# Bilinear interaction on eight cores: the later x and w loads are moved from SyncE's queue to ScalarE's, behind the first product

## The chip, the cores and the metric

The kernel runs on the 8 cores of one Trainium2 chip. All cores run the same program on their own share of the data and don't exchange anything. The metric is the device time of the slowest core in microseconds (us). Three runs of the kernel before took 125.33, 125.52 and 125.72 us; their median, 125.52 us, is the time before.

## The reference

For each row b of the batch (2048 rows) there are 32 field vectors of 64 numbers. For each of the 496 pairs of fields i < j there is a 64 x 64 weight. The result for a pair is the i-th vector times its weight, multiplied element by element by the j-th vector:

```python
i_idx, j_idx = jnp.triu_indices(nf, k=1)
v_i = feature_emb[:, i_idx, :]
v_j = feature_emb[:, j_idx, :]
proj = jnp.einsum('bpd,pde->bpe', v_i, bilinear_W)
return proj * v_j
```

All is in fp32. The output (2048 x 496 x 64) is far larger than the inputs.

## The kernel before, in words

A core takes a quarter of the rows (512) and half of the output columns of every pair (32 of 64). Its rows are four tiles of 128 (`TILES`); its pairs are eight chunks (`CHUNKS`), each with the pairs of four fields, two from the low end and two from the high end, so that all chunks have 1984 output columns. A step s is one chunk c with one tile t: `c, t = divmod(s, TILES)`, so the four tiles go by under chunk 0, then under chunk 1, and so on, 32 steps in all.

What a step does on each engine:

- TensorE transposes the step's two pairs of fields from `x_sb` into a turn bank (`turn`, L185 to L199); in the steps of chunk 0 it first waits for the tile's load (L189). ScalarE copies the turn bank to `xT` in three copies (L176 to L178).
- TensorE then makes three units of products (`products`, L201 to L214) into three PSUM slots, from `xT` and the chunk's weights `w_raw[c]`; at the first step of a chunk it waits for that chunk's load (L222). Each unit is two matmuls on the two halves of the array's rows; each signals `products_ready` of its half. Behind the first unit of a step stand the transposes for a step ahead (L225 to L227): for the next one while s < 3, for two ahead afterwards.
- VectorE multiplies each unit from PSUM with the second field's columns of `x_sb` and writes to one of 16 buffers of `stage` (L245).
- SyncE stores the finished buffer with one transfer of 992 KB (L151). It keeps two stores in flight: before it issues store s it waits until store s - 2 has landed (L149), and then for VectorE's three units (L150).

SyncE's queue also carries all loads, ahead of the stores: w0, x0, w1, x1, x2, x3, then w2 to w7 (L137 to L142). `x_sb` holds all four tiles and `w_raw` all eight chunks, so no load waits for a buffer. Transfers that one engine issues are started in the order of issue, so the first store stands behind the last load. ScalarE issues no transfer; GpSimd builds the identity for the transposes.

Of the kernel before, what the change touches and what calls it, by code (L numbers as in the profile page):

```python
# [10 lines left out]
def bilinear_interaction_kernel(  # L11
# [23 lines left out]
    TILES = B // ROWS  # L35
    DUOS = F // 2
    CHUNKS = DUOS // 2
# [4 lines left out]
    XT_STEPS = 5  # L42
    STAGES = 16
    IN_FLIGHT = 2
    FIRST_WS = 2
    W_COLS, CHUNK_COLS = w.shape[2], out.shape[2]

    def pairs_of(field):
        return F - 1 - field

    def chunk_fields(c):

        low, high = c, DUOS - 1 - c
        return [2 * low, 2 * low + 1, 2 * high, 2 * high + 1]
# [10 lines left out]
    def unit_of(c, k):  # L65

        low, high = c, DUOS - 1 - c
        if k == 2:
            spans = [(2 * high + 1 - half, 0, pairs_of(2 * high + 1 - half)) for half in range(2)]
        else:  # L70
            spans = []
            for half in range(2):
                n = pairs_of(2 * low + half)
                first = (n + 1) // 2
                spans.append((2 * low + half, 0, first) if k == 0 else (2 * low + half, first, n))
        return [(half, field, p, q) for half, (field, p, q) in enumerate(spans) if q > p]

    UNITS = 3

    def halves_through(half, s, k):  # L80

        return sum(half == h for b in range(s + 1) for j in range(UNITS if b < s else k + 1)
                   for h, _, _, _ in unit_of(b // TILES, j))
# [12 lines left out]
    x_v = x.rearrange("(t b) f d -> t b (f d)", b=ROWS)  # L96
    out_v = out.rearrange("c (t b) n -> c t b n", b=ROWS)

    with ExitStack() as ctx:  # L99
        def sb(name, shape, dt=fp32):  # L100
            return ctx.enter_context(nc.sbuf_tensor(name, shape, dt))

        def sem(name):
            return ctx.enter_context(nc.semaphore(name))

        x_sb = sb("x_sb", [ROWS, TILES, F, D])

        xT = [sb(f"xT{r}", [2 * D, 2 * ROWS]) for r in range(XT_STEPS)]
        w_raw = [sb(f"w_raw{c}", [2 * D, W_COLS]) for c in range(CHUNKS)]
# [9 lines left out]
        x_loaded = [sem(f"x_loaded{t}") for t in range(TILES)]  # L119
        w_loaded = [sem(f"w_loaded{c}") for c in range(CHUNKS)]  # L120
        turned = sem("turned")
        xT_ready = sem("xT_ready")
        products_ready = [sem(f"products_ready{half}") for half in range(2)]
# [5 lines left out]
        @block.sync  # L129
        def _(sp):  # L130
            def load_x(t):
                sp.dma_start(x_sb[:, t].rearrange("b f d -> b (f d)"), x_v[t, :, :]).then_inc(x_loaded[t], 16)  # L132

            def load_w(c):
                sp.dma_start(w_raw[c][:, :], w[c, :, :]).then_inc(w_loaded[c], 16)  # L135

            for n in range(TILES):  # L137
                if n < FIRST_WS:
                    load_w(n)
                load_x(n)  # L140
            for c in range(FIRST_WS, CHUNKS):
                load_w(c)  # L142

            for s in range(STEPS):
                c, t = divmod(s, TILES)
                if s >= IN_FLIGHT:

                    f = s - IN_FLIGHT
                    sp.wait_ge(stored[f % STAGES], 16 * (f // STAGES + 1))  # L149
                sp.wait_ge(unit_done, UNITS * (s + 1))  # L150
                sp.dma_start(out_v[c, t, :, :], stage[:, s % STAGES, :]).then_inc(stored[s % STAGES], 16)  # L151


            for s in range(STEPS - STAGES, STEPS):
                sp.wait_ge(stored[s % STAGES], 16 * (s // STAGES + 1))
# [9 lines left out]
        @block.scalar  # L165
        def _(act):

            for s in range(STEPS):
                act.wait_ge(turned, s + 1)
                if s >= XT_STEPS:  # L170

                    for half in range(2):
                        act.wait_ge(products_ready[half], halves_through(half, s - XT_STEPS, UNITS - 1))
                turn, stacked = turn_bank[s % TURN_BANKS], xT[s % XT_STEPS]

                nc.scalar.copy(stacked[:, 0:ROWS], turn[:, 0:ROWS])  # L176
                nc.scalar.copy(stacked[0:D, ROWS:2 * ROWS], turn[D:2 * D, ROWS:2 * ROWS])  # L177
                nc.scalar.copy(stacked[D:2 * D, ROWS:2 * ROWS], turn[0:D, ROWS:2 * ROWS]).then_inc(xT_ready, 1)  # L178

        @block.tensor  # L180
        def _(pe):

            pe.wait_ge(ident_ready, 1)

            def turn(s):  # L185

                c, t = divmod(s, TILES)
                if c == 0:
                    pe.wait_ge(x_loaded[t], 16)  # L189
                if s >= TURN_BANKS:  # L190

                    pe.wait_ge(xT_ready, s - TURN_BANKS + 1)
                fields = chunk_fields(c)
                for g in range(2):
                    first = fields[2 * g]
                    done = nc.tensor.transpose(turn_bank[s % TURN_BANKS][:, g * ROWS:(g + 1) * ROWS],  # L196
                                               x_sb[:, t, first:first + 2].rearrange("b m d -> b (m d)"),
                                               ident[:, :])
                done.then_inc(turned, 1)  # L199

            def products(s, k):  # L201

                c, number, stacked = s // TILES, UNITS * s + k, xT[s % XT_STEPS]
                if number >= SLOTS:

                    pe.wait_ge(unit_done, number - SLOTS + 1)
                g = 1 if k == 2 else 0
                for half, field, p, q in unit_of(c, k):
                    start = pairs_of(2 * c + half) if g else 0
                    nc.tensor.matmul(slot[number % SLOTS][:, half * BANK:half * BANK + (q - p) * E],  # L210
                                     stacked[half * D:(half + 1) * D, g * ROWS:(g + 1) * ROWS],
                                     w_raw[c][half * D:(half + 1) * D, (start + p) * E:(start + q) * E],
                                     start=True, stop=True,
                                     tile_position=(half * D, 0)).then_inc(products_ready[half], 1)  # L214

            turn(0)
            for s in range(STEPS):
                c, t = divmod(s, TILES)

                pe.wait_ge(xT_ready, s + 1)  # L220
                if t == 0:
                    pe.wait_ge(w_loaded[c], 16)  # L222
                for k in range(UNITS):
                    products(s, k)
                    if k == 0:  # L225
                        for ahead in turns_at[s]:
                            turn(ahead)  # L227

# [72 lines left out]
```

## Time and profile before

| what | value |
|---|---|
| three runs | 125.33, 125.52, 125.72 us |
| the profiled execution's own time | 125.93 us |
| its span on the slowest core (core 6) | 124.2 us |
| spans of the eight cores | 121.2 to 124.2 us |
| TensorE, VectorE, ScalarE busy on core 6 | 81.9, 79.2, 26.5 us |
| bytes moved by core 6 | 40.85 MB, mean 329 GB/s |

The span runs from the first to the last instruction on a core; the run's own time also holds what lies around it. Busy times are unions of instructions. The DMA share is the mean busy share of the core's 16 DMA engines, and GB/s is what they moved, loads and stores together. The queue of an engine that issues transfers is written with a q (SPq is SyncE's).

### The profile page before, as it was taken

Reading aid. Unit: us, or ns where it says so; the run is one execution under the profiler, and the core shown is the slowest. Engines: PE = TensorE matmul, PEld = TensorE weight load, DVE = VectorE, ACT = ScalarE, POOL = GpSimd, SP = SyncE. Lnnn points to the kernel's source line nnn. Section 1 sums busy time; section 2 is a strip of 40 time slices with the busy share of each in tenths; the row PEclk is TensorE's granted clock in tenths of the full one; section 3 lists DMA queues with packets and bytes.
Section 4 is the critical chain, followed back from the end, with each engine's and each line's share of the span. In section 5 each row is a group of like instructions: output and inputs, shape, how many; then the busy total and the mean of one; then the engine's idle time right before and its main releaser. Section 6 shows DMA issues by size and latency. Waiting matters only on the chain.

```text
span 124.2 us, 1362 instructions; the slowest of 8 cores (121.2 to 124.2 us)
## 1 busy us (share of the span) xinstructions
PE 81.9 (66%) x440; PEld 39.1 (32%) x440; DVE 79.2 (64%) x188; ACT 26.5 (21%) x97; POOL 0.7 (1%) x6
## 2 busy tenths in 40 slices
PE   0005799999999999999999999999983000000000
PEld 0002244544454445445544544454430000000000
DVE  0000449999999999999999999999998000000000
ACT  4002103352243224323422332242200000000000
POOL 2000000000000000000000000000000000000000
PEclk9999999999999999999999999999999555555555
DMA  2999999999896899999989999959998999999994
GB/s 36 278 300 328 338 322 309 311 353 436 338 368 240 368 384 338 348 355 333 363 307 366 358 348 338 355 212 409 343 350 325 353 345 361 348 350 348 353 368 179
DMA packets 6343, 40.85 MB, mean 329 GB/s; under 512 B 704, under 2 KB 704, under 8 KB 5824
## 3 DMA queue, kind: packets, MB, share of 16 engines
q1 hardware_dynamic: 6336, 40.77, 92.4%
q8 instruction: 3, 0.05, 0.3%
q14 instruction: 4, 0.03, 0.2%
HBM read 8.26 MB, written 32.51 MB: 328 GB/s over the span
## 4 chain that ended last, share of the span: by engine, by line
DVE 47%; PE 17%; DMA 10%; issue 2%; SPq 1%; DVEq 0%
DVE stage L245 47%; PE slot L210 14%; DMA x_sb<-x 10%; PE turn_bank L196 3%; SPq L135 1%; DVEq L99 0%; SPq L132 0%
## 5 line engine op out<-in xcount | busy, mean ns | idle before, releaser
L245 DVE TENSOR_TENSOR stage<-slot,x_sb 128x448 f32<-128x448 f32 (+12 forms) x188 | 79.2, 498 | 16.5 <-PE slot L210 16.3
L210 PE MATMUL slot<-w_raw,xT 64*128 64x448 f32 (+12 forms) x376 | 71.7, 494 | 1.9 <-ACT xT L178 0.9
L210 PEld LDWEIGHTS slot<-w_raw,xT 64*128 64x128 f32 x376 | 32.5, 190 | 26.4 <-issue 10.0
L176 ACT COPY xT<-turn_bank 128x128 f32<-128x128 f32 x32 | 8.5, 266 | 60.8 <-PE turn_bank L196 60.7
L196 PE MATMUL turn_bank<-ident,x_sb 128*128 128x128 f32 x64 | 14.3, 309 | 10.6 <-DMA x_sb<-x 10.6
L196 PEld LDWEIGHTS turn_bank<-ident,x_sb 128*128 128x128 f32 x64 | 6.6, 145 | 28.1 <-issue 23.4
L177 ACT COPY xT<-turn_bank 64x128 f32<-64x128 f32 x32 | 8.4, 263 | 0.4
L178 ACT COPY xT<-turn_bank 64x128 f32<-64x128 f32 x32 | 8.2, 258 | 0.4
L176 ACT ACT_TABLE_LOAD x1 | 1.3, 1283 | 0.7 <-PEq L286 0.7
L162 POOL TENSOR_SCALAR_AFFINE_SELECT ident<-ident 128x128 f32<-128x128 f32 x1 | 0.3, 294 | 0.2 <-POOL ident L160 0.2
L160 POOL MEMSET ident<- 128x128 f32 x1 | 0.2, 206 | 0.3 <-POOLq L286 0.3
L286 POOL MEMSET const-bfloat16-1.0<- 128x1 bf16 x1 | 0.1, 102 | 0.0
L286 POOL MEMSET const-uint8-127<- 128x1 uint8 x1 | 0.1, 102 | 0.0
L286 POOL MEMSET const-float32-0.0<- 128x1 f32 x1 | 0.1, 99 | 0.2 <-issue 0.2
L286 POOL MEMSET const-float32-1.0<- 128x1 f32 x1 | 0.1, 99 | 0.0
## 6 DMA issues: line engine op xcount, KB each, us to landing
out<-stage SPq DMA_DIRECT2D x32, 992.0 KB, 5.9
x_sb<-x SPq DMA_DIRECT2D x4, 1024.0 KB, 13.3
w_raw<-w SPq DMA_DIRECT2D x8, 496.0 KB, 20.0
```

The lines of the kernel that those rows point to most:

```text
L135: sp.dma_start(w_raw[c][:, :], w[c, :, :]).then_inc(w_loaded[c], 16)
L160: nc.gpsimd.memset(ident[:, :], 0.0).then_inc(ident_zero, 1)
L162: nc.gpsimd.affine_select(out=ident[:, :], in_=ident[:, :], compare_op=ALU.not_equal, fill=1.0, base=0, pattern=[[-1, ROWS]], channel_mult ...
L176: nc.scalar.copy(stacked[:, 0:ROWS], turn[:, 0:ROWS])
L177: nc.scalar.copy(stacked[0:D, ROWS:2 * ROWS], turn[D:2 * D, ROWS:2 * ROWS])
L178: nc.scalar.copy(stacked[D:2 * D, ROWS:2 * ROWS], turn[0:D, ROWS:2 * ROWS]).then_inc(xT_ready, 1)
L196: done = nc.tensor.transpose(turn_bank[s % TURN_BANKS][:, g * ROWS:(g + 1) * ROWS], x_sb[:, t, first:first + 2].rearrange("b m d -> b (m d)"),
L210: nc.tensor.matmul(slot[number % SLOTS][:, half * BANK:half * BANK + (q - p) * E], stacked[half * D:(half + 1) * D, g * ROWS:(g + 1) * ROW ...
L245: done = nc.vector.tensor_tensor(stage[:, s % STAGES, a * E:(a + q - p) * E].rearrange("b (p e) -> b p e", e=E), slot[number % SLOTS][:, h ...
L286: nc = _bacc.Bacc("TRN2", target_bir_lowering=False, num_devices=1)
```

## The change

SyncE now issues x0, w0 and x1 and then goes on to its stores. ScalarE issues the other loads: in step 0, after its three copies, it waits for the first product of half 0 and then issues x2, x3 and w1; in step 1, after its copies, it issues w2 to w7. On TensorE the transposes for the next step stand behind the third unit of products instead of the first in steps 0, 1 and 2; from step 3 on they stand behind the first unit as before.

```diff
-    FIRST_WS = 2
...
-            def load_w(c):
-                sp.dma_start(w_raw[c][:, :], w[c, :, :]).then_inc(w_loaded[c], 16)
-
-            for n in range(TILES):
-                if n < FIRST_WS:
-                    load_w(n)
-                load_x(n)
-            for c in range(FIRST_WS, CHUNKS):
-                load_w(c)
+            load_x(0)
+            sp.dma_start(w_raw[0][:, :], w[0, :, :]).then_inc(w_loaded[0], 16)
+            load_x(1)
...
                 nc.scalar.copy(stacked[D:2 * D, ROWS:2 * ROWS], turn[0:D, ROWS:2 * ROWS]).then_inc(xT_ready, 1)
+                if s == 0:
+
+                    act.wait_ge(products_ready[0], 1)
+                    for n in range(2, TILES):
+                        act.dma_start(x_sb[:, n].rearrange("b f d -> b (f d)"), x_v[n, :, :]).then_inc(x_loaded[n], 16)
+                for c in range(1, 2) if s == 0 else range(2, CHUNKS) if s == 1 else ():
+                    act.dma_start(w_raw[c][:, :], w[c, :, :]).then_inc(w_loaded[c], 16)
...
                 for k in range(UNITS):
                     products(s, k)
-                    if k == 0:
+
+                    if k == (UNITS - 1 if s < TILES - 1 else 0):
                         for ahead in turns_at[s]:
                             turn(ahead)
```

## Rows read from the trace of the kernel before

**Rows 1.** The page, core 6: GB/s in 40 slices of 3.1 us, and HBM bytes.

```profile
GB/s 36 278 300 328 338 322 309 311 353 436 338 368 240 368 384 338 348 355 333 363 307 366 358 348 338 355 212 409 343 350 325 353 345 361 348 350 348 353 368 179
...
HBM read 8.26 MB, written 32.51 MB: 328 GB/s over the span
```

**Rows 2.** The chain of waits in order of time, its last piece: start, us, what.

```profile
95.18 0.56 DVE stage L245
```

**Rows 3.** SyncE's waits in total: us, times, longest us.

```profile
SPq L151 <- DMA out<-stage: 83.5, 30, 9.4
```

**Rows 4.** Stretches of core 6; the last three columns: TensorE clock, DMA share, GB/s.

```profile
8.00:28.00 20.00, 16.38 (x68) 7.47 (x70) 11.62 (x23) 5.50 (x21) 0.00 (x0) 1.00 0.99 326
28.00:33.00 5.00, 4.93 (x30) 2.36 (x30) 4.92 (x13) 1.57 (x6) 0.00 (x0) 1.00 1.02 422
33.00:98.00 65.00, 60.61 (x346) 29.31 (x346) 62.67 (x154) 18.09 (x69) 0.00 (x0) 0.99 0.93 339
98.00:118.00 20.00, 0.00 (x0) 0.00 (x0) 0.00 (x0) 0.00 (x0) 0.00 (x0) 0.50 1.00 350
...
120.00:122.00 2.00, 0.00 (x0) 0.00 (x0) 0.00 (x0) 0.00 (x0) 0.00 (x0) 0.50 1.07 440
```

**Rows 5.** The same stretches of core 7.

```profile
8.00:28.00 20.00, 16.66 (x68) 7.42 (x70) 11.49 (x23) 5.50 (x21) 0.00 (x0) 1.00 1.00 326
28.00:33.00 5.00, 4.93 (x30) 2.36 (x30) 4.92 (x13) 1.57 (x6) 0.00 (x0) 1.00 0.97 410
33.00:98.00 65.00, 60.70 (x346) 29.40 (x346) 62.76 (x154) 18.09 (x69) 0.00 (x0) 0.99 0.96 356
98.00:118.00 20.00, 0.00 (x0) 0.00 (x0) 0.00 (x0) 0.00 (x0) 0.00 (x0) 0.50 0.99 353
```

**Rows 6.** Spans of the cores, the slowest and the fastest.

```profile
core 6: 124.2 us, clock 0.889
core 7: 121.2 us, clock 0.901
```

**Rows 7.** Stretches of core 6 at the beginning; columns as in rows 4.

```profile
2.00:8.00 6.00, 0.00 (x0) 0.00 (x0) 0.00 (x0) 0.02 (x1) 0.00 (x0) 1.00 0.91 249
8.00:10.00 2.00, 0.20 (x1) 0.23 (x2) 0.00 (x0) 0.00 (x0) 0.00 (x0) 1.00 1.01 336
10.00:12.00 2.00, 1.10 (x4) 0.57 (x5) 0.00 (x0) 0.79 (x3) 0.00 (x0) 1.00 1.02 321
```

**Rows 8.** The page, DMA issues of the loads: count, KB each, us to landing.

```profile
x_sb<-x SPq DMA_DIRECT2D x4, 1024.0 KB, 13.3
w_raw<-w SPq DMA_DIRECT2D x8, 496.0 KB, 20.0
```

**Rows 9.** Line 132 on core 6, the load of x0 alone.

```profile
L132 SPq DMA_DIRECT2D x_sb<-x x1: 421/421/421, 1.2 to 1.2; - x1
...
DMA to landing us min/median/max: 8.5/8.5/8.5
```

**Rows 10.** Timeline of core 6, 0 to 30 us: start, us, engine, line, what, idle before.

```profile
0.74 0.38 SPq L135 DMA_DIRECT2D w_raw<-w  x1
...
4.24 4.61 SPq L135 DMA_DIRECT2D w_raw<-w  x6
...
9.80 0.66 PE L196 MATMUL turn_bank<-ident,x_sb 128*128 128x128 f32 x2 [9.80 <-DMA x_sb<-x]
...
11.36 2.07 PE L210 MATMUL slot<-w_raw,xT 64*128 64x512 f32 x4 [0.90 <-ACT xT L178]
...
18.17 3.39 SPq L151 DMA_DIRECT2D out<-stage  x2
```

**Rows 11.** Timeline of SyncE's queue on core 6, the issue of one store.

```profile
40.07 0.33 SPq L151 DMA_DIRECT2D out<-stage  x1
```

**Rows 12.** Short stretches of core 6; columns as in rows 4.

```profile
2.50:3.00 0.50, 0.00 (x0) 0.00 (x0) 0.00 (x0) 0.00 (x0) 0.00 (x0) 1.00 0.81 127
...
40.50:41.00 0.50, 0.50 (x4) 0.14 (x3) 0.50 (x2) 0.00 (x0) 0.00 (x0) 1.00 0.49 206
```

## The prediction

> **What bounds the kernel now.** I began with the page's slices of DMA traffic and its HBM line [rows 1]. The reader is to see that from the second slice to the last but one the core moves 212 to 436 GB/s, mostly near 340, and that the bytes are 8.26 MB of reads and 32.51 MB of writes. Then I asked where the arithmetic ends. The chain of waits shows the last VectorE product at 95.18 us, done by 95.7 [rows 2], in a span of 124.2 us: the last 28 us are stores alone, and before that SyncE spent 83.5 us waiting for earlier stores to land [rows 3]. So the transfers set the end and the arithmetic has some 28 us to spare. Nothing on TensorE, VectorE or ScalarE matters unless it leaves the transfer engines without work.
>
> Next, what bounds the transfers. I read the stretches of core 6 [rows 4] and of its neighbour core 7 [rows 5] together, because they are the slowest and the fastest core (124.2 and 121.2 us [rows 6]) and because core 6 moves 440 GB/s from 120 to 122 us [rows 4], as core 7 is ending. That is two cores sharing one limit. From 98 to 118 us, stores alone, they move 350 + 353 = 703 GB/s together; from 33 to 98 us 339 + 356 = 695. From 8 to 28 us, almost only loads, they move 326 + 326 = 652. Between, from 28 to 33 us, when the stores that had queued up behind the loads begin, both run at over 400 (422 and 410), and this lasts no longer. So the steady rate of a core is 326 GB/s with loads and about 352 with stores, both with the transfer engines fully busy (shares of 0.99 to 1.00). The beginning is slower still: 249 GB/s from 2 to 8 us [rows 7].
>
> The bytes don't change with this edit. It can move the time only by (a) the rate at which loads run once they run beside stores, (b) an interval in which nothing is queued, (c) the arithmetic becoming late enough to starve the stores.
>
> **The change, part by part.**
>
> *Fewer loads ahead.* x0, w0 and x1 are 1024 + 496 + 1024 KB [rows 8], 2.61 MB. Core 6 has moved 249 x 6 + 336 x 2 = 2166 kB by 10 us and goes on at 321 GB/s [rows 7], so the engines would be done with them at 10 + 439/321 = 11.4 us. Before, more loads stood behind these. Now nothing does, until ScalarE has seen the first product.
>
> *When the first product is there.* Before, x0 was issued at 1.18 us and landed 8.5 us later [rows 9], at 9.7, with w0 ahead of it. Now w0 comes second, and the pair is the same 1.56 MB, so w0 lands at about 9.7 us. The turn of x0 (0.66 us on TensorE, then three ScalarE copies up to 11.36 [rows 10], so 1.6 us after 9.80) is done in the time that w0 takes, hence the first product starts about 9.7 instead of 11.36. The first pair of products took 2.07 us [rows 10]; ScalarE is released at about 11.8 and issues x2, x3 and w1.
>
> *The hole.* From issue to busy engines: a store issued at 40.07 us into a nearly idle queue [rows 11] finds the engines half busy from 40.5 to 41 us [rows 12], about 0.7 us; with the very first load, issued at 0.74 [rows 10], the engines are 0.81 busy from 2.5 to 3 us [rows 12], so up to 1.7 us. So x2 flows from 12.5 to 13.5 us, against 11.4: a hole of 1.1 to 2.1 us. It may be smaller, down to about 0.5, since w0 has less queued behind it and the last of 16 engines, which sets the landing, may be less late. I take 1.3 us, near the low end because the store's 0.7 us is from a chip already running, as here. Both cores of a pair wait at the same time, so neither uses the other's share: **+1.3 us**, bounds +0.5 and +2.1.
>
> *Loads beside stores.* Before, the first store was issued at 18.17 us [rows 10]. Now the first step's products start 1.7 us sooner and no longer wait for x1 in their middle (before, the transpose of x1 stood after the first unit), so I expect the first store issued at about 15 us and flowing at 16. Of 8.26 MB of loads, 2.61 are done ahead and about 1.0 MB flows alone from 12.7 to 16 us (3.3 x 326); some 4.6 MB are left to run beside stores. At 326 GB/s they cost 14.1 us, at the stores' 352 they would cost 13.1. If each kind keeps its rate the mixture gains 0; if the stores' writes fill what the loads leave, it gains 1.0 us. No stretch of the trace shows a steady mixture, and these two rows are the nearest ones; I take the middle, **-0.5 us**. Farther bounds: the 4.6 MB of stores that run beside them might fall to the loads' rate (+1.0 us), or all 9.2 MB might go at the 422 of 28 to 33 us (21.8 us in place of 27.2, -5.4 us).
>
> Here a rule stands against the change. The Trainium skill, DMA: Bandwidth & Descriptors, section "Issuing engines are not separate DMA queues", says that transfers issued by different engines run on the same 16 engines and interleave, so that a second issuer saves no more than its issue time. By it the mixture gains nothing and the sum would be +1.3 instead of +0.8 us.
>
> *ScalarE as an issuer.* SyncE spent 4.61 us on issuing six w loads [rows 10]. ScalarE does that after the copies of the second step, so the third step's copies may wait up to 4.6 us. They would wait for x2 anyway, which lands about 16.5 us. TensorE and VectorE stand behind them, and with them the third store. By then two stores and 3 MB of w are queued, so the transfer engines have work; and VectorE's 28 us of margin [rows 2] cover it. Cost 0; without that cover, up to 4.6 us. For the same reason the later place of the transposes (a wait for the copies, 0.9 us between 10.46 and 11.36 [rows 10], in each of three steps, not hidden on TensorE) costs 0. x3 and w1 share with stores and land some microseconds later than now; steps 3 and 4 then start at about the time they start now. SyncE issues nine loads fewer, on a queue that waits anyway: 0.
>
> **Sum**: +1.3 - 0.5 = +0.8 us. The profiled execution took 125.93 us for a span of 124.2; the median of the three runs is 125.52, 0.41 lower. I put the difference on the median: 126.3 us.
>
> **Rivals.**
>
> *The stores fill what the loads leave* (the other side). From about 16 us on both kinds are queued, and the limit that two cores share is used at the stores' 352 or a little above. For it: the pair's 652 against 703. Against: the loads kept the engines fully busy, so no idle time is there to be filled. Price: -1.0 with the hole at its low end of 0.5, -0.5 us: 125.0. It decides as soon as the gain exceeds the hole by 0.38 us. In its strong form the mixture runs at 422 as from 28 to 33 us: -5.4 + 1.3, 121.4. Against that: this rate didn't last beyond 5 us [rows 4, 5]. The Trainium skill, HBM Reference, "Specifications (TRN2)", gives a pair of cores about 716 GB/s together; at half of it the 9.2 MB would cost 25.7 in place of 27.2 us, -1.5, and the time would be 125.3. The trace's 703 agrees, its 832 from 28 to 33 us goes beyond it.
>
> *Even.* Gain and hole cancel, or the hole is covered by x1 landing late: -1.0 + 1.0, 125.5.
>
> *The mixture is slower than either.* The stores beside the loads fall to 326 and the hole stays: +1.0 + 1.3, 127.8; more if the slow start of 249 GB/s [rows 7] comes back when x2 starts on idle engines (1 us at 249 instead of 326 is 0.24 us).
>
> *The change does not do what it says*: if ScalarE's first wait ended only after x1, stores and loads would still overlap, and only the hole would grow; that is the upper end above.
>
> **How the numbers follow.** Forecast (+0.4 to +1.6 us) 0.30; mixture slower than either 0.17; even 0.19; stores fill 0.22, strong form 0.12. A measurement of this kernel can tell about 0.3%, 0.38 us, from no change. Faster: 0.34. Same: 0.19. Slower: 0.47. The range reaches from 123.9, which leaves out most of the strong form, to 128.3, which takes in the slower mixture with the hole near its upper end; the forecast's own range is 125.9 to 127.1.
>
> **What would show it.** In the changed profile: a dip of the DMA share between 11 and 13.5 us of about 1.3 us (the hole), a first store issued near 15 us, and, from 16 us to the landing of the last w (some time after 35 us), a rate per core of 326 to 352. VectorE's last product still well ahead of the end. A rate of over 360 there, steady for 10 us, would make the forecast wrong on the fast side; under 320, on the slow side; a dip of under 0.5 us would take away the loss; and a second dip between 16 and 30 us would mean that the arithmetic starves the stores, which I priced at nothing.

## The result and the profile after

The changed kernel takes **128.69 us** (median of 6 runs) where the kernel before took 125.47 in the same series: ratio **1.0243**, 95% interval 1.0216 to 1.0270, slower by about 3 us. Two of the six executions (130.93 and 130.76 us) fell in a slower state of the chip, and the ratio goes by the other four, whose median is 128.51. The forecast was 126.3 (range 123.9 to 128.3). The sign was right, the time lies beyond the range.

The profiled execution took 128.34 us, with a span of 126.6. The page of the changed kernel, core 6 (DMA share in tenths and GB/s in 40 slices of 3.2 us, then the queues: packets, MB, share of 16 engines):

```profile
DMA  3986499999999999789898999999979999999993
GB/s 65 287 237 236 129 228 336 387 287 346 335 295 364 378 410 351 271 356 366 306 409 331 361 351 334 369 381 364 339 279 416 351 354 356 339 356 349 356 391 153
...
q1 hardware_dynamic: 5040, 35.11, 76.9%
q10 hardware_dynamic: 1296, 5.65, 14.5%
```

Beside [rows 1], slices 4 to 6 stand out: 236, 129 and 228 GB/s where the kernel before moved 328, 338 and 322. From slice 7 on both kernels move about the same. The 5.65 MB on q10 are the loads on ScalarE's queue.

The timeline of the changed kernel on core 6 (start, us, engine, line, what, idle before):

```profile
8.03 0.66 PE L196 MATMUL turn_bank<-ident,x_sb 128*128 128x128 f32 x2 [8.03 <-DMA x_sb<-x]
...
9.97 3.83 PE L210 MATMUL slot<-w_raw,xT 64*128 64x512 f32 x10 [1.28 <-DMA w_raw<-w]
...
12.05 0.86 ACTq L176 DMA_DIRECT2D x_sb<-x  x2
...
15.00 23.64 SPq L144 DMA_DIRECT2D out<-stage  x5
```

The first product starts at 9.97 us (forecast 9.7), ScalarE is released at 12.05 (11.8), the first store is issued at 15.00 (15). Before, the products began at 11.36 and the first store was issued at 18.17 [rows 10]. So the early part came as worked out. What follows is the hole. Half-microsecond stretches of the changed kernel, core 6 (last three columns: TensorE clock, DMA share, GB/s):

```profile
13.50:14.00 0.50, 0.50 (x5) 0.44 (x3) 0.35 (x1) 0.00 (x0) 0.00 (x0) 1.00 0.00 0
14.00:14.50 0.50, 0.43 (x2) 0.03 (x1) 0.50 (x2) 0.04 (x1) 0.00 (x0) 1.00 0.31 49
14.50:15.00 0.50, 0.00 (x0) 0.00 (x0) 0.47 (x2) 0.49 (x2) 0.00 (x0) 1.00 0.90 197
```

And core 7, which shares the limit with core 6; first its issue of x2 and x3, in the timeline of its ScalarE:

```profile
11.00 0.86 ACTq L176 DMA_DIRECT2D x_sb<-x  x2
```

Then the short stretches of core 7:

```profile
11.00:11.50 0.50, 0.50 (x3) 0.11 (x3) 0.42 (x1) 0.00 (x0) 0.00 (x0) 1.00 0.00 0
11.50:12.00 0.50, 0.50 (x4) 0.32 (x1) 0.50 (x2) 0.00 (x0) 0.00 (x0) 1.00 0.34 33
...
13.00:13.50 0.50, 0.38 (x2) 0.00 (x0) 0.50 (x2) 0.08 (x1) 0.00 (x0) 1.00 0.93 393
```

Core 7 issued x2 at 11.00 and had data flowing before 12, after about 1 us. Core 6 issued at 12.05 and had nothing until after 14, about 2.2 us later, while core 7 moved 393 GB/s by itself. Core 6's engines stood idle for some 2 us, core 7's for less than 1. It is so in all four pairs: ScalarE issued x2 on cores 1, 2, 5 and 6 at 11.95, 11.59, 11.98 and 12.05 us, on their neighbours 0, 3, 4 and 7 at 10.64, 11.14, 11.23 and 11.00, and it is the core that issued second whose data came late.

How much of the loss is that? The mean rate since the start gives the bytes moved by core 6 and core 7 in one profiled execution of each kernel. The changed kernel, core 6:

```profile
0.00:20.00 20.00, 9.00 (x26) 4.57 (x26) 5.07 (x10) 2.85 (x7) 0.70 (x6) 1.00 0.72 199
0.00:98.00 98.00, 83.60 (x428) 41.06 (x428) 75.09 (x179) 26.40 (x97) 0.70 (x6) 0.95 0.91 319
```

The changed kernel, core 7:

```profile
0.00:20.00 20.00, 9.95 (x28) 5.12 (x30) 5.15 (x10) 3.64 (x10) 0.70 (x6) 1.00 0.83 255
0.00:98.00 98.00, 82.89 (x440) 40.54 (x440) 79.24 (x188) 26.45 (x97) 0.70 (x6) 0.99 0.93 333
```

The same stretches of the kernel before, core 6:

```profile
0.00:20.00 20.00, 8.53 (x28) 3.70 (x30) 3.96 (x8) 3.64 (x10) 0.70 (x6) 1.00 0.88 267
0.00:98.00 98.00, 81.92 (x440) 39.14 (x440) 79.21 (x188) 26.45 (x97) 0.70 (x6) 0.99 0.93 328
```

The kernel before, core 7:

```profile
0.00:20.00 20.00, 8.84 (x28) 3.66 (x29) 3.86 (x8) 3.64 (x10) 0.70 (x6) 1.00 0.91 276
0.00:98.00 98.00, 82.29 (x440) 39.18 (x440) 79.18 (x188) 26.45 (x97) 0.70 (x6) 1.00 0.95 341
```

By 20 us the two cores together are (267 + 276 - 199 - 255) x 20 = 1.78 MB behind, which at their steady 703 GB/s [rows 4, 5] is 2.5 us. By 98 us it is (328 + 341 - 319 - 333) x 98 = 1.67 MB, 2.4 us. So nearly all was lost before 20 us and nothing was won back or lost for good afterwards, although all the mixing of loads and stores lies there. The stretches of that part, the changed kernel, core 6:

```profile
16.00:20.00 4.00, 3.21 (x12) 1.53 (x8) 2.50 (x5) 0.00 (x0) 0.00 (x0) 1.00 0.92 229
...
24.00:40.00 16.00, 14.03 (x63) 6.70 (x62) 10.64 (x24) 4.71 (x18) 0.00 (x0) 0.75 1.02 328
...
20.00:48.00 28.00, 25.00 (x116) 12.13 (x116) 20.03 (x47) 7.85 (x30) 0.00 (x0) 0.82 1.02 354
```

And core 7:

```profile
16.00:20.00 4.00, 3.10 (x12) 1.69 (x10) 2.58 (x5) 0.79 (x3) 0.00 (x0) 1.00 0.95 277
...
24.00:40.00 16.00, 15.83 (x88) 7.83 (x90) 15.49 (x37) 5.83 (x23) 0.00 (x0) 1.00 1.02 332
...
20.00:48.00 28.00, 26.93 (x152) 13.28 (x148) 25.97 (x61) 9.44 (x36) 0.00 (x0) 1.00 1.02 358
```

The kernel before from 16 to 20 us, core 6:

```profile
16.00:18.00 2.00, 2.00 (x8) 0.89 (x6) 1.18 (x3) 0.00 (x0) 0.00 (x0) 1.00 0.97 320
18.00:20.00 2.00, 2.00 (x13) 1.01 (x12) 1.52 (x5) 0.79 (x3) 0.00 (x0) 1.00 0.98 291
```

The kernel before, core 7:

```profile
16.00:20.00 4.00, 4.00 (x18) 1.73 (x15) 2.60 (x6) 0.79 (x3) 0.00 (x0) 1.00 1.00 326
```

Three things are to be seen. First, behind the hole comes a slow stretch: 229 and 277 GB/s from 16 to 20 us, where the kernel before moved 305 (the mean of 320 and 291) and 326. That is 0.50 of the 1.78 MB, or 0.7 us at 703 GB/s; the hole itself is the other 1.28 MB, or 1.8 us. This is no slow start as at the very beginning [rows 7], since core 7 had moved 418 GB/s from 14 to 16 us. Why it comes stays open. Second, from 24 to 40 us the mixture runs at 328 and 332, the rate of loads. Third, over the whole mixed part, its fast first and last microseconds included, it is 354 + 358 = 712. A view of a few microseconds would have told any story here; the sum over the stage is what counts.

The spans of the changed kernel's cores:

```profile
core 0: 123.2 us, clock 0.890
core 1: 126.4 us, clock 0.888
core 2: 126.1 us, clock 0.874
core 3: 123.7 us, clock 0.893
core 4: 124.6 us, clock 0.882
core 5: 126.5 us, clock 0.880
core 6: 126.6 us, clock 0.869
core 7: 123.3 us, clock 0.893
```

In each pair (0 and 1, 2 and 3, ...) one core ends 1.9 to 3.3 us after the other. It is the one that stood idle longer: from 12 to 14 us the DMA share is 0.00 to 0.03 on cores 1, 2, 5 and 6 and 0.77 to 0.94 on the others. Since the metric is the slowest core, this unevenness comes on top of the lost transfer time. Over the timed runs that are compared (for the kernel before, those beside experiments 1 to 4), the mean span rose from 122.7 to 124.9 us and the slowest core's from 123.7 to 126.8: 2.2 us of lost transfer and 0.9 us of unevenness.

The arithmetic is not it. The last piece of the changed kernel's chain of waits:

```profile
101.72 0.57 DVE stage L246
```

VectorE ends at 102.3 us, 6.6 later than before [rows 2], and still 24 us ahead of the end.

### The profile page after: what moved, and what is told of

It reads as the page before. It is cut to its first block, busy times and chain, and to the rows that moved or that the text cites. A ratio compares the mean times of both kernels' runs of the same rounds, so it can differ in the third digit from the quotient of the medians.

```text
span 126.6 us, 1362 instructions; the slowest of 8 cores (123.2 to 126.6 us)
## 1 busy us (share of the span) xinstructions
PE 86.2 (68%) x440; PEld 42.0 (33%) x440; DVE 79.4 (63%) x188; ACT 26.4 (21%) x97; POOL 0.7 (1%) x6
## 3 DMA queue, kind: packets, MB, share of 16 engines
q10 hardware_dynamic: 1296, 5.65, 14.5%
## 4 chain that ended last, share of the span: by engine, by line
DVE 44%; DMA 17%; PE 16%; issue 2%; ACT 1%; DVEq 0%; SPq 0%; ACTq 0%
DVE stage L246 44%; PE slot L210 13%; DMA x_sb<-x 10%; DMA w_raw<-w 7%; PE turn_bank L196 3%; DVEq L98 0%; SPq L131 0%; ACTq L176 0%; ACT xT L171 0%; ACT xT L169 0%; ACT xT L170 0%
## 5 line engine op out<-in xcount | busy, mean ns | idle before, releaser
L210 PE MATMUL slot<-w_raw,xT 64*128 64x480 f32 (+12 forms) x376 | 75.0, 515 | 5.0 <-ACT xT L171 2.7
L210 PEld LDWEIGHTS slot<-w_raw,xT 64*128 64x128 f32 x376 | 35.0, 198 | 33.1 <-issue 13.1
L196 PE MATMUL turn_bank<-ident,x_sb 128*128 128x128 f32 x64 | 15.0, 322 | 9.8 <-DMA x_sb<-x 9.8
```

## The experiments

Two theories stood after the result. **Empty queue**: the loss comes from the stretch in which nothing is queued, and the mixture costs nothing. **Slow mixture**: loads and stores together run at the loads' rate (24 to 40 us above), and that costs about 2 us.

**1. The wait alone taken away.**

```diff
                 if s == 0:
-                    act.wait_ge(products_ready[0], 1)
                     for n in range(2, TILES):
```

> ScalarE issues its loads right after its first copies, without the wait for the first product (the buffers are free, the wait protects nothing). Theory 'empty queue' (the loss comes from the stretch in which nothing is queued, about 1.9 us per core, and from the first store being held behind ScalarE's loads, about 0.6 us; the mixture of loads and stores costs nothing): 126.8 us (126.3 to 127.3), and no stretch with a DMA share near 0 between 11 and 15 us. Theory 'slow mixture' (loads and stores together run at some 320 GB/s per core where stores alone run at 352, and this costs about 2 us between 24 and 40 us; the hole is paid back afterwards): 128 us or more.

Measured: 125.83 us, ratio 1.0020 (0.9985 to 1.0055). One wait makes the difference of 2.4%: without it the changed kernel is not to be told from the one before. The stretch from 10 to 16 us shows DMA shares of 0.99 to 1.08 on core 6. It came out below the whole range that "empty queue" had given (126.3 to 127.3): that theory had left 0.6 us for a first store held behind ScalarE's loads, and no such loss is there.

**2. No hole, but 3 MB of loads beside stores.**

```diff
             load_x(1)
+            load_x(2)
+            load_x(3)
+            sp.dma_start(w_raw[1][:, :], w[1, :, :]).then_inc(w_loaded[1], 16)
...
-                    act.wait_ge(products_ready[0], 1)
-                    for n in range(2, TILES):
-                        act.dma_start(...)
-                for c in range(1, 2) if s == 0 else range(2, CHUNKS) if s == 1 else ():
+                for c in range(2, CHUNKS) if s == 1 else ():
```

> SyncE issues x0, w0, x1, x2, x3 and w1 at once, ScalarE issues w2 to w7 after its second copies: the queue never runs empty, and 3 MB of loads still run beside stores. Theory 'empty queue': as the kernel before, 125.5 us (124.9 to 126.1). Theory 'slow mixture': 127.0 to 127.8 us, since two thirds of the mixed loads are left.

Measured: 126.10 us, ratio 1.0046 (1.0010 to 1.0082). "Slow mixture" is out as the main cause. But the mixture gained nothing: this version is about 0.5% slower than the kernel before.

**3. w2 to w7 issued one per step.**

```diff
-                for c in range(1, 2) if s == 0 else range(2, CHUNKS) if s == 1 else ():
+                for c in range(s + 1, s + 2) if s + 1 < CHUNKS else ():
```

> The changed kernel, but ScalarE issues w2 to w7 one per step (steps 1 to 6) in place of all six after step 1. Theory 'empty queue' with the first store held behind ScalarE's issues: the first store's data flow within 2.5 us of its issue (4.4 to 5.4 us in the changed kernel) and the time falls by about 0.6 us, 128.1. Theory 'slow mixture': unchanged, 128.7 us (128.3 to 129.1).

Measured: 129.34 us, ratio 1.0299 (1.0230 to 1.0368). A miss: I had thought that the first store was held behind ScalarE's six issues. It takes as long without them (issue to landing 12.6 us on core 2 of this run, 12.2 on core 6 of the changed kernel), and no time is won.

**4. The transposes put back behind the first unit.**

```diff
-                    if k == (UNITS - 1 if s < TILES - 1 else 0):
+                    if k == 0:
```

> The changed kernel with the transposes back behind the first unit in steps 0 to 2. Both theories: unchanged, 128.7 us (128.3 to 129.1), since the arithmetic has some 25 us of margin. If the later transposes starve the stores, it falls by up to 1 us; if they help the first store, it rises, as the first step then waits for x1 again.

Measured: 128.96 us, ratio 1.0270 (1.0188 to 1.0352). As expected, this is not to be told from the changed kernel (1.0243). The interval is wide; run 9 is the sharper test.

**5. A longer wait.**

```diff
-                    act.wait_ge(products_ready[0], 1)
+                    act.wait_ge(products_ready[0], halves_through(0, 0, UNITS - 1))
```

> The changed kernel with a longer wait: ScalarE waits for the last product of step 0 on half 0, not for the first, so its loads are issued about 1.7 us later. Theory 'empty queue': the queue stays empty 1.7 us longer and the time grows by 1.3 to 2.0 us, to 130.0 to 130.7. Rival 'restart' (a fixed price for starting loads anew on idle engines, whatever the length of the hole): unchanged, 128.7 us (128.3 to 129.2).

Measured: 131.34 us, ratio 1.0445 (1.0414 to 1.0477), 2.0% or 2.5 us more than the changed kernel for an issue 1.8 us later (13.84 in place of 12.05 us on core 6). The loss grows with the hole, which excludes a fixed price for the restart as all of it. It grows by more than the 1.3 to 2.0 us that I had allowed: the mean of the eight spans rises by 2.2 us (125.05 to 127.26) and the slowest by 2.9. Stretches of core 6 of this run:

```profile
14.00:16.00 2.00, 0.49 (x2) 0.21 (x2) 1.16 (x3) 0.76 (x3) 0.00 (x0) 1.00 0.00 0
16.00:18.00 2.00, 1.92 (x10) 1.11 (x10) 0.69 (x2) 0.03 (x1) 0.00 (x0) 1.00 0.57 139
```

Here nothing moves until after 16 us.

**6. One more load ahead, the wait kept.**

```diff
             load_x(1)
+            load_x(2)
...
-                    for n in range(2, TILES):
+                    for n in range(3, TILES):
```

> The changed kernel with x2 issued by SyncE behind x1, and the wait of ScalarE kept: 1 MB more is queued, which lasts about 3 us, longer than the hole. Theory 'empty queue': 125.7 us (125.2 to 126.4) and no stretch with a DMA share near 0. Rival 'late loads' (loads that start on ScalarE's queue only after the first product cost time in themselves): 127 us or more.

Measured: 126.90 us, ratio 1.0090 (1.0064 to 1.0116). Without the hole (the DMA share stays at 0.98 to 1.06 from 10 to 16 us on core 0) most of the loss is gone, with the wait still in its place. But 0.9% is left, above what "empty queue" said. Runs 8 and 10 ask where it is from.

**7. The hole alone, put into the kernel before.** The transposes also stand as in the changed kernel (not shown).

```diff
-            for n in range(TILES):
-                if n < FIRST_WS:
-                    load_w(n)
-                load_x(n)
-            for c in range(FIRST_WS, CHUNKS):
-                load_w(c)
+            load_x(0)
+            load_w(0)
+            load_x(1)
+            sp.wait_ge(products_ready[0], 1)
+            load_x(2)
+            load_x(3)
+            for c in range(1, CHUNKS):
+                load_w(c)
...
```

> The kernel before with the hole alone: SyncE issues x0, w0, x1, waits for the first product, and then issues all other loads on its own queue ahead of its stores (transposes placed as in the changed kernel). No load stands beside a store. Theory 'empty queue': 127.7 to 128.7 us, that is nearly all of the loss, with spans of the two cores of a pair 2 to 3 us apart. Theory 'slow mixture': the hole is worth at most 1.3 us, 126.8 us or less.

Measured: 128.83 us, ratio **1.0241** (1.0204 to 1.0279), against 1.0243 for the change. Nothing is issued by ScalarE and no load runs beside a store. Run 9 has the same order of loads and transposes without the wait and costs nothing, so the hole by itself costs as much as the whole change. The late restart of one core in a pair is there too, on SyncE's own queue. In the timeline of this run's SyncE, core 6:

```profile
11.80 0.80 SPq L132 DMA_DIRECT2D x_sb<-x  x2
```

Stretches of core 6 of this run:

```profile
12.00:13.00 1.00, 1.00 (x4) 0.33 (x1) 1.00 (x2) 0.00 (x0) 0.00 (x0) 1.00 0.00 0
13.00:14.00 1.00, 1.00 (x6) 0.62 (x3) 0.73 (x3) 0.00 (x0) 0.00 (x0) 1.00 0.00 0
14.00:15.00 1.00, 0.15 (x1) 0.00 (x0) 0.73 (x3) 0.79 (x3) 0.00 (x0) 1.00 0.68 213
```

In the timeline of SyncE, core 7:

```profile
11.10 0.80 SPq L132 DMA_DIRECT2D x_sb<-x  x2
```

Stretches of core 7:

```profile
11.00:12.00 1.00, 1.00 (x6) 0.53 (x3) 0.82 (x2) 0.00 (x0) 0.00 (x0) 1.00 0.00 0
12.00:13.00 1.00, 1.00 (x5) 0.54 (x3) 0.73 (x2) 0.00 (x0) 0.00 (x0) 1.00 0.72 147
```

Issued 0.7 us apart, they start some 2 us apart, and end 4.0 us apart. The spans:

```profile
core 6: 126.5 us, clock 0.866
core 7: 122.5 us, clock 0.891
```

**8. As 6, but without a load beside a store.** In the kernel before, with the order of the diff above, x2 stands ahead of the wait:

```diff
             load_x(1)
+            load_x(2)
             sp.wait_ge(products_ready[0], 1)
-            load_x(2)
             load_x(3)
```

> As the run with x2 ahead (x0, w0, x1 and x2 issued at once, the other loads after the first product), but the other loads go on SyncE's own queue ahead of its stores, so none runs beside a store. That run took 126.9 us without a hole, 0.9% over before. Theory A (the rest is the price of loads beside stores): 125.6 us (125.2 to 126.0). Theory B (the rest is the price of issuing the other loads late): 126.7 to 127.1 us.

Measured: 126.22 us, ratio 1.0009 (0.9980 to 1.0038). The kernel before took 126.15 us in the series of runs 8 to 10, so the ratio counts and not the time. Loads issued late cost nothing as long as the queue doesn't run empty. What run 6 has and this run has not is loads on ScalarE's queue beside stores, so its 0.9% goes with them; but run 1 has the same mixture, with x3 and w1 issued sooner and x2 on ScalarE's queue as well, and shows 0.2% (at most 0.55%). So a fixed price of loads beside stores is not shown. The profile of run 6 names a rival that no run separates: a second, shorter hole near the end of the loads, on both cores of a pair at once. Core 0 moves 119 and 143 GB/s in the two microseconds from 46 to 48 (DMA shares 0.29 and 0.34), core 1 91 and 32 in those from 45 to 47 (0.23 and 0.08).

**9. The order of the loads alone.** The diff of run 7 without its wait.

> The kernel before with the order of the loads and the place of the transposes of the changed kernel, and nothing else: SyncE issues x0, w0, x1, x2, x3, w1 to w7 at once, then its stores. Both theories: as before, 125.6 us (125.2 to 126.0).

Measured: 126.03 us, ratio 0.9992 (0.9965 to 1.0018): the order of the loads and the place of the transposes together are worth nothing that could be measured.

**10. All of x ahead, w beside the stores.**

```diff
             load_x(1)
+            load_x(2)
+            load_x(3)
...
-                    for n in range(2, TILES):
-                        act.dma_start(...)
```

> The changed kernel with x2 and x3 issued by SyncE behind x1; ScalarE issues w1 after the first product and w2 to w7 after its second copies. Less is left to run beside stores than in the run with x2 ahead. Theory A (price of loads beside stores): between before and that run, 125.9 to 126.5 us. Theory B (price of issuing late): 126.7 to 127.1 us.

Measured: 126.69 us, ratio 1.0044 (1.0017 to 1.0070), between runs 8 and 6, as a price of loads beside stores would have it. The time lies just above the range expected for that price (125.9 to 126.5); by the ratio it fits, and the intervals of runs 8, 10 and 6 overlap in part, so this is weak support.

No version beat the kernel before by more than the noise.

## Why the prediction was wrong

Its steps, one by one:

- *The transfers bound the kernel, the arithmetic has some 28 us to spare*: right. VectorE ended 6.6 us later and that cost nothing; runs 4 and 9 show no effect of the place of the transposes.
- *First product 9.7 us, first store issued near 15 us*: right (9.97 and 15.00).
- *The hole, +1.3 us with bounds +0.5 and +2.1*: the mechanism right, **the size wrong; this is the step that failed**. Alone it costs 2.41% or 3.0 us (run 7). Three things were missed. I took the restart from a store's 0.7 us from issue to data (a store issued beside another one still in flight) and let both cores of a pair wait at the same time; here it took about 1 us on the core that issued first and over 2 on the other. I counted only the idle engines, 1.8 us on cores 6 and 7, but a slow stretch of 0.7 us came behind them (229 and 277 GB/s from 16 to 20 us); the prediction had mentioned a slow start and had priced it at 0.24 us. And I put the loss of an average core on the metric, which is the slowest core's: the hole leaves the two cores of a pair 3.0 us apart on average over the timed runs, where it was 1.0.
- *Loads beside stores, -0.5 us between 0 and -1.0*: **no such gain is there**. Three of the four versions with this mixture and no hole are slower than the kernel before, by 0.44% to 0.90% or 0.6 to 1.1 us (runs 2, 10 and 6); the fourth, run 1, is not to be told from it (0.20%), nor is run 8, the control without the mixture (0.09%). This comes nearest to the rival "the mixture is slower than either" (127.8), to which I had given 0.17, but that the loads beside the stores are the cause is argued and not shown. The rule that stood against the change is that of the Trainium skill, DMA: Bandwidth & Descriptors, "Issuing engines are not separate DMA queues": a second issuer saves no more than issue time. The runs agree with it as far as they go: none shows a gain from ScalarE's queue (1.0020 to 1.0090 in runs 1, 2, 6 and 10).
- *ScalarE as an issuer costs 0*: consistent with run 1, where it issues the same nine loads at a ratio of 1.0020.

The two terms don't add. The hole alone costs 2.41% (run 7), and the whole change, with the mixture in it, 2.43%. The bytes say the same: 2.5 us behind at 20 us, 2.4 at 98. Why the mixture costs nothing more once there is a hole stays open, and so does why run 1, with the same mixture, costs less than run 6. What makes the core of a pair that issues second start so late stays open too.

## What to carry to other kernels

On a kernel that the transfers bound, what counted here is that something is always queued: the order of the loads was worth nothing (run 9), and the second issuing queue brought no gain. Before a load is put behind a wait, add up how long the bytes ahead of it last (here 2.6 MB, done at some 12 us) and compare with when the wait ends plus the restart (12.05 + 2.2 us); one more load ahead of the wait (runs 6 and 8) was enough to close the gap. And where two cores share a limit, price a hole by the core that restarts last.

## What was not expected of the hardware

- After a hole, the two cores of a pair don't restart alike: about 1 us from issue to data on the one that issues first (core 7: 11.00 to before 12), over 2 us on the other (core 6: 12.05 to after 14), on ScalarE's queue and on SyncE's alike (run 7: 11.10 to after 12, and 11.80 to after 14).
- After the hole the pair runs slowly for some microseconds: 229 and 277 GB/s from 16 to 20 us in the changed kernel, and in run 7, where all stores stand behind the loads, 272 and 288 from 20 to 24 us, against 326 when loads run on [rows 4]. So it does not need stores beside the loads.
- The Trainium skill, HBM Reference, "Specifications (TRN2)", gives about 716 GB/s for two cores. The pair's mean over the mixed 28 us, 712, agrees with it. In parts of that stretch the pair moved less (328 + 332 from 24 to 40 us) and more (398 + 426 from 20 to 24 us).
- On core 6 TensorE's granted clock fell to 0.50, the lower of its two levels (1.2 GHz), shortly before 22 us and was back at 1.00 from 32 us on; the mean from 24 to 40 us is 0.75. Before it fell, TensorE was busy 2.31 of the 4 us from 18 to 22 us, with a wait for x2; before it rose, it was busy all of the time from 28 to 32 us. On core 7 the clock stayed at 1.00 (busy 15.83 of 16 us from 24 to 40 us). VectorE ends at 102.3 us on core 6 and at 96.1 on core 7, without cost here; how much of this is the clock and how much the late x3, no run separates.
